# A graph attention sweep: each edge's `er` and score bound made batch by batch instead of once per super

## What was changed

The 14 products, the reduce and the two operations for the bound are cut into seven pieces of 2 products, one reduce, and two operations of the bound. The piece of batch 0 stays at the head of the super; the piece of batch k+1 is put into batch k, behind its one-hot operations and ahead of its wait for the exponentials. `hit` is still made at once. The semaphore `edge_steps` counts 1 + 4 x 7 steps in a super instead of 5.

```diff
-                        lk = linker("edge_steps", qa * 5)
-                        lk(v.tensor_tensor(hit[:, :, :], spread(iota[:, 0:W], 1, TS),
-                                           spread(ld[:, bass.ds(sp_no * TS, TS)], 2, W), ALU.is_equal))
+                        link_edges = linker("edge_steps", qa * (1 + 4 * BATCHES))
+                        link_edges(v.tensor_tensor(hit[:, :, :], spread(iota[:, 0:W], 1, TS),
+                                                   spread(ld[:, bass.ds(sp_no * TS, TS)], 2, W), ALU.is_equal))
...
-                        for i in range(NP):
-                            ins = picked(i, er_b[:, :, bass.ds(bases[i], W)])
-                        lk(ins)
-                        lk(v.tensor_reduce(by_edge(er_e), windows, AX, ALU.add))
+
+                        def pick_er(k):
+                            for i in range(k * BT // GT, (k + 1) * BT // GT):
+                                ins = picked(i, er_b[:, :, bass.ds(bases[i], W)])
+                            link_edges(ins)
+                            edges = slice(k * BT * H, (k + 1) * BT * H)
+                            link_edges(v.tensor_reduce(by_edge(er_e)[:, edges], windows[:, edges, :], AX, ALU.add))
+
+                        def bound_scores(k):
+                            b = slice(k * BT, (k + 1) * BT)
+                            most = most_e[:, b, :]
+                            if exact:
+                                link_edges(v.tensor_tensor(most, most, spread(unmet[:, b], 2, H), ALU.add))
+                            else:
+                                link_edges(v.tensor_tensor(most, er_e[:, b, :], spread(gmx[:, :], 1, BT), ALU.add))
+                            link_edges(v.scalar_tensor_tensor(out=most, in0=most, scalar=SLOPE, in1=most, op0=ALU.mult,
+                                                              op1=ALU.max))
...
                         else:
-                            lk(v.tensor_tensor(most_e[:, :, :], er_e[:, :, :], spread(gmx[:, :], 1, TS), ALU.add))
-                        lk(v.scalar_tensor_tensor(out=by_edge(most_e), in0=by_edge(most_e), scalar=SLOPE,
-                                                  in1=by_edge(most_e), op0=ALU.mult, op1=ALU.max))
+                            pick_er(0)
+                            bound_scores(0)
...
+                            if not exact and k < BATCHES - 1:
+                                pick_er(k + 1)
+                                bound_scores(k + 1)
                             dve.wait_ge(S("exps_set"), qa * BATCHES + (k + 1))
```

More of the change, by code:

```diff
@@ L961, in sweep @@
                         windows = prod[:, :, :, :].rearrange("p t h w -> p (t h) w")
-                        for i in range(NP):
-                            ins = picked(i, er_b[:, :, bass.ds(bases[i], W)])
-                        lk(ins)
-                        lk(v.tensor_reduce(by_edge(er_e), windows, AX, ALU.add))
+                        def pick_er(k):
[13 more added lines that the diff above has]
+                                                              op1=ALU.max))
                         if exact:
+                            for k in range(BATCHES):
+                                pick_er(k)
                             lk2 = linker(f"most_steps{l}", rounds * (SUPERS * (2 + 2 * NP)) + ql * 4)
@@ L976, in sweep @@
                             lk2(v.tensor_tensor(by_edge(most_e), by_edge(most_e), by_edge(er_e), ALU.add))
-                            lk(v.tensor_tensor(most_e[:, :, :], most_e[:, :, :], spread(unmet[:, :], 2, H), ALU.add))
-                        else:
-                            lk(v.tensor_tensor(most_e[:, :, :], er_e[:, :, :], spread(gmx[:, :], 1, TS), ALU.add))
-                        lk(v.scalar_tensor_tensor(out=by_edge(most_e), in0=by_edge(most_e), scalar=SLOPE,
-                                                  in1=by_edge(most_e), op0=ALU.mult, op1=ALU.max))
+                            for k in range(BATCHES):
+                                bound_scores(k)
+                        else:
+                            pick_er(0)
+                            bound_scores(0)
                         for k in range(BATCHES):
```

## What the kernel has to compute

```python
for l in range(3):
    ht = jnp.einsum('nd,rdo->nro', h, W_rel[l])
    h_rel = segment_sum(ht[src, etype], dst) + h @ W_loop[l] + b_rel[l]
    z = (h @ W_gat[l]).reshape(n, 4, 32)
    el = jnp.sum(z * attn_l[l], axis=-1)
    er = jnp.sum(z * attn_r[l], axis=-1)
    e = leaky_relu(el[src] + er[dst], 0.2)
    ex = jnp.exp(e - segment_max(e, dst)[dst])
    alpha = ex / segment_sum(ex, dst)[dst]
    h_gat = segment_sum(alpha[:, :, None] * z[src], dst) + b_gat[l]
    hc = concat([h_rel, h_gat]) @ W_fuse + b_fuse
    if l == 0:
        hc = hc * sigmoid(concat([hc, avg]) @ W_gate + b_gate)
    h = relu(hc)
```

## Baseline

| | before |
|---|---|
| median of 3 runs | 3847.42 us |
| the profiled execution | 3828.35 us |
| its span in the profile | 3826.6 us |
| busy: POOL / TensorE / DVE / ScalarE | 2589.4 / 2496.8 / 2270.4 / 812.6 us |
| granted TensorE clock, mean | 0.82 of full speed |
| gathers (L417) | 2352, the first at 546.1 us, the last at 3749.2 us |

### Profiler output for the unedited kernel

The page is one execution under the profiler, slowest core; times in us unless marked ns, Lnnn a source line. Parts: engine busy times, 40 slices in busy tenths (PEclk is TensorE's granted clock), DMA queues, the critical chain, the costliest instruction groups (busy, mean ns, idle before and its releaser), DMA issues.

```text
span 3826.6 us, 61909 instructions
## 1 busy us (share of the span) xinstructions
PE 2496.8 (65%) x13358; PEld 1895.8 (50%) x13358; DVE 2270.4 (59%) x8888; ACT 812.6 (21%) x2626; POOL 2589.4 (68%) x2803
## 2 busy tenths in 40 slices
PE   1888556766666666676665666666766666666665
PEld 1454334554555555354554554555355555555553
DVE  4988455555555555556555555555665555555555
ACT  0554231111111111231111111111211111111112
POOL 1466547777777777267777777776477777777772
PEclk9999787878888887787878887878878788878878
DMA  1000012222222222122222222221122222222221
GB/s 56 1 0 0 1 49 52 52 52 53 53 52 52 53 52 53 26 52 52 53 52 52 53 52 52 53 53 47 46 53 53 52 52 53 53 52 53 52 53 45
DMA packets 96706, 176.89 MB, mean 46 GB/s; under 512 B 39554, under 2 KB 56840, under 8 KB 96402
## 3 DMA queue, kind: packets, MB, share of 16 engines
q0 software_dynamic: 75264, 159.11, 16.4%
q1 hardware_dynamic: 21394, 17.29, 1.6%
HBM read 168.06 MB, written 8.19 MB: 46 GB/s over the span
## 4 chain that ended last, share of the span: by engine, by line
POOL 33%; PE 23%; DVE 15%; issue 15%; DMA 5%; DVEq 4%; POOLq 3%; ACT 1%; SPq 1%; ACTq 0%
POOL rows L417 28%; PE banks L457 23%; POOL acc L366 5%; DMA rows<-table,idx 4%; DVE prod L956 2%; DVE mov L995 2%; DVE er_e L965 2%; DVEq L946 2%; DVE acc L820 2%; DVE mov L1000 1%; POOLq L362 1%; DVE score L987 1%; DMA er_b<-in_src 1%; DVE score L988 1%; DVE hit L952 1%
## 5 line engine op out<-in xcount | busy, mean ns | idle before, releaser
L417 POOL DMA_INDIRECT rows<-table,idx x2352 | 2313.1, 983 | 750.7 <-issue 707.4
L457 PE MATMUL banks<-mov,rows 128*128 128x240 f32 x4704 | 1446.2, 468 | 1056.7 <-DVE mov L1000 1054.0
L457 PEld LDWEIGHTS banks<-mov,rows 128*128 128x128 f32 x4704 | 1084.2, 243 | 1346.6 <-ACT agg_flat L1187 1182.1
L995 DVE TENSOR_SCALAR mov<-iota,relkey 128x192 f32<-128x192 f16 x2352 | 643.7, 334 | 4.9
L457 PEld LDWEIGHTS banks<-agg_flat,wrel_sb 128*128 128x128 f32 x2784 | 466.5, 213 | 10.8 <-issue 0.9
L457 PE MATMUL banks<-agg_flat,wrel_sb 128*128 128x168 f32 x2784 | 461.6, 329 | 0.3 <-ACT agg_flat L1187 0.2
L1187 ACT ACTIVATE agg_flat<-banks 128x240 f32<-128x240 f32 x1182 | 396.7, 365 | 282.2 <-PE banks L457 276.6
L1226 ACT ACTIVATE ex<-score 128x16 f32<-128x16 f32 x588 | 127.4, 217 | 1510.1 <-DVE score L990 1510.1
L987 DVE TENSOR_TENSOR score<-rows,er_e 128x16 f32<-128x16 f32 x588 | 111.3, 189 | 536.7 <-DMA rows<-table,idx 525.3
L1000 DVE TENSOR_TENSOR mov<-hit,ex 128x192 f32<-128x192 f32 x588 | 205.1, 349 | 369.8 <-ACT ex L1226 369.8
L820 DVE TENSOR_TENSOR acc<-acc,part 128x36 f32 x1218 | 241.7, 198 | 177.9 <-ACT part L1197 22.5
(11 more groups left out here) (181 smaller groups left out, 1626.3 us busy)
## 6 DMA issues: line engine op xcount, KB each, us to landing
rows<-table,idx POOLq DMA_INDIRECT x2352, 2.5
table<-rows SPq DMA_DIRECT2D x18, 257.8 KB
x_t<-h_t SPq DMA_DIRECT2D x1, 1600.0 KB, 6.9
er_b<-x_t SPq DMA_DIRECT2D x1, 1600.0 KB, 6.8
er_b<-in_x SPq DMA_DIRECT2D x1, 1562.5 KB
out_x<-er_b SPq DMA_DIRECT2D x2, 500.0 KB
out_x<-er_b SPq DMA_DIRECT2D x1, 562.5 KB
er_b<-in_edge_weight SPq DMA_DIRECT2D x1, 390.6 KB
```

Of the source, the lines that this page charges most:

```text
L417: pool.indirect_dma_start(rows[:, t, 0:width], None, table[:, :], bass.IndirectOffsetOnAxis(ap=idx[:, b, t:t + 1], axis=0)).then_inc(gathe ...
L457: return nc.tensor.matmul(o, a, b, start=start, stop=stop)
L995: v.tensor_scalar(mov[:, t // GT, t % GT, 0:RC], iota16[:, 0:RC], relkey[:, bass.ds(sp_no * TS + t, 1)], None, ALU.is_equal)
```

## Forecast, written ahead of the run

The prediction took GpSimd's gathers to bound the kernel in the sweeps. Per super, 0.4 us for the pieces less 0.61 for the long gather gave -0.2 us, times 84 about -17 us: 3830 us, between 3795 and 3875.

## Timing with the edit

The kernel now needs 1.6% less time.

With the change the kernel takes 3782.12 us (median of 4 runs, 3768.94 to 3789.20), beside 3844.17 us of the kernel before in its 4 runs (3824.54 to 3851.41). The ratio is 0.9835, with a 95% interval of 0.9809 to 0.9860: about 62 us faster.

The account below looks back on a forecast made before the run.

Parts of the forecast that it names:

- The gathers bound the sweeps: In the sweeps, GpSimd's 2352 gathers set the beat at 1.303 us each, busy and idle; DVE, TensorE and ScalarE follow.
- DVE's shorter head by itself is worth nothing: At the head of a super, some 5 us less on DVE only turns into longer waits for gathered rows.
- The one gather of 1.55 us in each super goes: Across the products' end and the reduce's start, the long gather goes: 0.61 us saved a super, 51 us over 84.
- The seven pieces give 0.4 us a super back: Pieces beside gathers: perhaps every second or third holds one up by 0.1 to 0.2 us, 0.4 us a super in all.
- The strongest way to the other side: In each super, all seven pieces hit the same gather part, costing 0.2 us each: 0.8 us more a super, 3914 us.
- What exactly held the gather: At the head, the 1.55 us gather ran across the end of 14 products and the reduce's start, 0.61 us over plain.

## Review

### Why the direction was right and the size was not

The main cause, shown: before the change, DVE made 14 products per super in one run of about 2.5 us without a gap, and the GpSimd gather that started over 1 us into the run was held until the run ended (one that starts earlier passes). Each of the 84 supers had one such gather, mostly of 1.55 us in place of 0.94, and as the gathers pace the sweeps, that is some 50 us of the end time. The change breaks the run into pairs of 0.42 us, and gathers of 1.3 us or more fall from 89 to 3. With the products merely parted into pairs by waits, all else left at the head of the super, the kernel gained 54 us, where the whole change gained 62 (54 to 73 by its interval). With the run of 14 put back alone, the changed kernel lost all of its gain (3864.87 us, against 3840.14 of the kernel before). With the run doubled to 28 products in the kernel before, the held gather took about 4 us, and the kernel 205 us more.

Point by point:

- *The gathers bound the sweeps, and DVE's shorter head by itself is worth nothing.* Right. POOL's idle time before its gathers stayed at 748 to 751 us in all six kernels, and the change of the median followed the change in the gathers' busy time each time, within 12 us. The size of the shortening was misjudged, with no effect on the sum: from the end of `hit` to the end of the bound the head took 4.83 us before and 1.37 after, 3.5 us less and not 5. DVE's idle time ahead of the weights fell by 171 us over the kernel, and its waits for rows by 230 us (525.3 to 295.8), with little to show for it at the end.
- *The one gather of 1.55 us in each super goes, 0.61 us times 84, 51 us.* Right. The excess of the gathers of 1.3 us or more over plain ones of 0.944 us fell from 53.4 to 2.3 us.
- *The seven pieces give 0.4 us a super back, 34 us.* This is the term that failed. It assumed that a piece of two products and a reduce holds every second or third gather that it meets by 0.1 to 0.2 us. The excess of all other gathers went from 41.0 to 37.4 us, so on balance the pieces cost nothing: -0.04 us a super in place of +0.4. The 163 gathers after the change that overlapped a pair of products and none of the one-hot operations (`tensor_scalar`, which build the rest of `mov`) took 0.008 us more than plain ones on average; of the other gathers below 1.3 us, those beside one-hot operations had 33.7 us of excess before and, with pairs or without, 31.8 after. Nor did the reduces hold anything: with the reduce alone cut into seven at the head, the held gather stayed at 1.55 us, and the 84 gathers that began over 1 us into the seven took 0.95 us at most. Without the term the forecast is 3796 us, still 14 us above the measured time. Of these, 3 us are the median of the kernel before, which a fourth run lowered to 3844.17 us, and 4 us the other gathers that became shorter; the remaining 7 us were not traced, and the runs after spread over 20 us.
- *The strongest way to the other side was that DVE keeps step with the gathers, so that each piece meets the same part of one every time.* The keeping in step is real: before the change the held gather began 1.7 to 1.9 us into the run in 83 of 84 supers, and after it the third and the fourth piece of a super began 0.37 to 0.45 us into a gather in 80 and 81 of them. But those gathers took 1.00 to 1.01 us on average, 0.06 above a plain one where the rival needed 0.2, and they lie beside one-hot operations besides: 3914 us was far off.
- *What exactly held the gather was left open between the end of the products and the start of the reduce.* In the trace of before, one follows the other by 0.03 us, so they could not be told apart there. The runs settle that the products hold: with 28 of them the reduce began 2.6 us or more into each held gather, when a plain one would have ended; and with the products in pairs and the reduce whole no gather there was held by over 0.1 us. The held gathers ended 0.811 to 0.823 us after the end of the product run in the kernel before (84 gathers), with its reduce cut into seven (83), with the run of 14 put back into the changed kernel (82) and with 28 products (84), however long they had been held. As a reduce begins 0.03 us behind the run in all four, whether the gap or the reduce's start lets the gather go is not shown.

The Trainium skill, "SBUF — State Buffer", section "Who interferes with whom", says that a DVE instruction with two SBUF inputs contends with a GpSimd instruction that reads SBUF, and that `tensor_reduce` never contends on trn2. The runs agree with both: the products with two inputs held gathers, which read `idx`, to 1.55 and 4.08 us, though not those that began early in a run; and with the products in pairs the gather that began 0.76 us ahead of a whole reduce of 1.55 us took 0.98 us and the next, inside it, 0.95 us. In the three kernels with a whole reduce 259 gathers began inside it, and none took over 0.96 us. The same section of the Trainium skill infers that `tensor_tensor` would leave descriptor generation alone; for these indirect gathers the measurement says otherwise, and decides.

### What to carry to other kernels

Where GpSimd's DMA issue sets the beat, look at the length of each issue in the timeline, not only at its count: the few long ones and the DVE run they end with are the cost, even where DVE has ample idle time. Break a long run of two-input DVE operations by a semaphore wait: behind every second product that cost DVE little (1.3 us a super here) and gave 54 us. Longer pieces were not tried, nor a break without a wait: in both kernels without the long holds a wait follows each pair. When two suspects follow one another within 0.03 us in every instance, stretch the first and see whether the hold begins before the second does.

### What was not expected of the hardware

- The hold lasts for the whole run, not for one operation. A gather that started, as most held ones did, 1.7 to 1.9 us into the run did not get in between two products whose starts are 0.169 us apart; it waited for the last of 14, and for the last of 28 in a run of 4.82 us. With a wait after each pair, 14 products in 3.79 us held two gathers by 0.04 us each at one head, and over all 84 heads none by more than 0.1 us.
- Where in the run a gather starts decides. In the four kernels with a run of 14 or 28 products, the 333 gathers that started in its first 1.01 us passed with 0.94 to 1.05 us, and the 336 that started 1.03 us into it or later waited for its end. In the kernel before, in the run that starts at 2025.05 us, the fourth product took 0.284 us in place of 0.25 and the next started 0.207 us later in place of 0.169, as if the gather had been let in there. Why it got in early in a run and none did later was not tested.
- Gathers of 1.00 to 1.10 us, some 0.1 us over a plain one, stay in all kernels (361 before, 301 after, 530 with the run put back). They are the largest excess left, 29.6 us after the change; 290 of those 301 overlap the one-hot `tensor_scalar` operations, beside 680 of the 1853 gathers below 0.95 us. Their cause was not isolated.
